# Two of four FFN score banks copied out by ScalarE, and the orders of all engines set anew

### What is the reference?

```python
# cross attention, per sequence
q, k, v = layernorm(x) @ Wq, ctx @ Wk, ctx @ Wv        # 16 heads of 64
attn = softmax(where(tril, q @ k.T / sqrt(64), -1e30))
x = x + tanh(g_xattn) * (concat(attn @ v) @ Wo)
# FFN block on y = layernorm(x)
idx = top_k(y @ w_router, 128)
s = y[idx]
q, k, v = rmsnorm(s, g1) @ W_qkv.T                     # 16 heads of 16
a = softmax(mask(q @ k.T / sqrt(16))) @ v @ W_out.T
h2 = rmsnorm(s + a, g2)
y[idx] = s + a + (silu(h2 @ W1.T) * (h2 @ W2.T)) @ W3.T
out = x + tanh(g_ffn) * y
```

### What was edited?

ScalarE gets a new step, A6c, that copies an FFN score bank from PSUM to SBUF. For banks 2 and 3, VectorE's V6 then reads the copy in place, and `scores` of visit 7 waits for the copy rather than for VectorE. Visit 6 still waits for V6 of banks 0 and 1. The lists of all four compute engines are put in another order: among it, `scores(i, 6)` and `scores(i, 7)` now stand side by side, F7(.., 3) moves from the end of a pass to the start of the next, ahead of `p_T1`, F6 moves ahead of `wo(i, 0, 0)`, and the counts of the filler transposes (`warm`) in the last pass differ.

```diff
@@ TensorE, scores(b, p)
-                elif p >= 6 and b >= 1:
-                    eng.wait_ge(fsm, 16 * (b - 1) + 8 * (p - 5))
+                elif p == 6 and b >= 1:
+                    eng.wait_ge(fsm, 16 * (b - 1) + 8)
+                elif p == 7 and b >= 1:
+                    eng.wait_ge(fcs, 2 * b)
@@ ScalarE, new
+            def A6c(b, r):
+                eng.wait_ge(fsp, b * 4 + r + 1)
+                need(eng, f13, 2, b, 0)
+                eng.activation(sf[:, r, :, :], bkS[:, r, :].rearrange("p (t k) -> p t k", t=4), ACT.Copy).then_inc(fcs, 1)
@@ VectorE, V6(b, r)
-                eng.wait_ge(fsp, b * 4 + r + 1)
-                if r >= 2:
-                    need(eng, f13, 2, b, 0)
+                if r < 2:
+                    eng.wait_ge(fsp, b * 4 + r + 1)
+                else:
+                    eng.wait_ge(fcs, b * 2 + r - 1)
                 for t in range(4):
                     hd = 4 * r + t
-                    eng.tensor_tensor_reduce(sf[:, r, t, :], bkS[:, r, t * P:(t + 1) * P], mask[:, P:2 * P], 1.0, 3e38,
+                    src = bkS[:, r, t * P:(t + 1) * P] if r < 2 else sf[:, r, t, :]
+                    eng.tensor_tensor_reduce(sf[:, r, t, :], src, mask[:, P:2 * P], 1.0, 3e38,
                                              ALU.add, ALU.min, mf[:, hd:hd + 1]).then_inc(fsm, 1)
@@ TensorE, start of a middle pass
             for i in range(1, B - 1):
+                if i > 1:
+                    F7(i - 2, 3)
+                p_T1(i - 1, 3)
                 scores(i, 0)
                 scores(i, 1)
+                if i > 1:
+                    F8(i - 2)
                 pv(i - 1, 6)
                 pv(i - 1, 7)
                 if i > 1:
-                    F8(i - 2)
+                    F10(i - 2)
                 proj(i, 2)
-                if i > 1:
-                    F10(i - 2)
@@ TensorE, second half of a middle pass
+                if i > 1:
+                    F15(i - 2)
                 scores(i, 4)
                 scores(i, 5)
                 pv(i, 2)
                 pv(i, 3)
                 F5(i - 1)
                 proj(i, 6)
+                F6(i - 1)
+                p_T0(i, 4)
+                wo(i, 0, 0)
                 wo(i, 0, 1)
-                p_T0(i, 4)
-                F6(i - 1)
                 p_T0(i, 5)
                 proj(i, 7)
+                prep_Tx(i + 1)
                 p_T1(i, 2)
-                prep_Tx(i + 1)
                 scores(i, 6)
+                scores(i, 7)
                 pv(i, 4)
                 pv(i, 5)
+                prep_Tc(i + 1)
                 F7(i - 1, 0)
-                if i > 1:
-                    F15(i - 2)
-                prep_Tc(i + 1)
-                scores(i, 7)
-                proj(i + 1, 0)
                 F7(i - 1, 1)
                 F7(i - 1, 2)
+                proj(i + 1, 0)
                 v_proj(i + 1, 0, 0)
                 p_T0(i, 6)
                 proj(i + 1, 1)
                 p_T0(i, 7)
                 v_proj(i + 1, 0, 1)
-                p_T1(i, 3)
-                F7(i - 1, 3)
@@ ScalarE, second half of a middle pass
                 exp(i, 4)
                 o_hi_(i, 1)
+                A5(i - 1)
                 exp(i, 5)
-                A5(i - 1)
+                A6c(i - 1, 2)
                 p0_copy(i, 4)
+                A6c(i - 1, 3)
+                A6(i - 1, 0)
                 p0_copy(i, 5)
-                A6(i - 1, 0)
                 A6(i - 1, 1)
@@ TensorE, last pass
-            warm(7, 128, 'p_T0 15 6')
+            warm(3, 128, 'p_T0 15 6')
-            warm(2, 128, 'p_T0 15 7')
+            warm(6, 128, 'p_T1 15 3')
+            warm(38, 128, 'F7 15 0')
+            F7(B - 1, 0)
             F15(B - 2)
-            warm(26, 128, 'F7 15 0')
-            F7(B - 1, 0)
-            warm(8, 128, 'F7 15 1')
+            warm(4, 128, 'F7 15 1')
@@ ScalarE, last pass
                 A5(B - 1)
+                A6c(B - 1, 2)
+                A6c(B - 1, 3)
                 A6(B - 1, 0)
```

More of the change, by code:

```diff
@@ L175, in build @@
                  "xr_in f_x1 fs1 fs2 fs3 fr2 fy fyh fyl fsc fp1 frk frs frs2 fpm fg fpt fptc fxs fms fr3 fp3 fh_hi fh_lo "
-                 "fqk fv fqk_cp fv_cp f5q f5k fqT fkT fsp fsm fex frc fnm fpp fpf fpo fo_hi fo_lo fup fu fm2 fr4 fp11 "
+                 "fqk fv fqk_cp fv_cp f5q f5k fqT fkT fsp fcs fsm fex frc fnm fpp fpf fpo fo_hi fo_lo fup fu fm2 fr4 fp11 "
                  "fh2_hi fh2_lo f12 fe fe3 fgl f13 fg_hi fg_lo fw3 fxp fx_hi fx_lo fsca fky ft1 fot out_d w3z").split()
@@ L181, in build @@
          xr_in, f_x1, fs1, fs2, fs3, fr2, fy, fyh, fyl, fsc, fp1, frk, frs, frs2, fpm, fg, fpt, fptc, fxs, fms, fr3, fp3,
-         fh_hi, fh_lo, fqk, fv, fqk_cp, fv_cp, f5q, f5k, fqT, fkT, fsp, fsm, fex, frc, fnm, fpp, fpf, fpo, fo_hi, fo_lo,
+         fh_hi, fh_lo, fqk, fv, fqk_cp, fv_cp, f5q, f5k, fqT, fkT, fsp, fcs, fsm, fex, frc, fnm, fpp, fpf, fpo, fo_hi, fo_lo,
          fup, fu, fm2, fr4, fp11, fh2_hi, fh2_lo, f12, fe, fe3, fgl, f13, fg_hi, fg_lo, fw3, fxp, fx_hi,
@@ L447, in _ @@
             prep(1)
-            prep_z(1)
             zero_w3_rest()
             normalise(0, 4)
-            normalise(0, 5)
+            prep_z(1)
             for i in range(1, B - 1):
+                normalise(i - 1, 5)
                 if i > 1:
+                    f_norm(i - 2, 0)
+                    f_norm(i - 2, 1)
                     f_norm(i - 2, 2)
@@ L461, in _ @@
                     rms2(i - 2)
+                prep(i + 1)
                 normalise(i, 1)
                 ln2(i - 1)
-                prep(i + 1)
                 y_low(i - 1)
@@ L467, in _ @@
                 normalise(i, 3)
+                rms1(i - 1)
+                prep_z(i + 1)
+                normalise(i, 4)
                 keep_y(i - 1)
[L469 to L474, removed]
+            normalise(B - 2, 5)
+            f_norm(B - 3, 0)
+            f_norm(B - 3, 1)
             f_norm(B - 3, 2)
@@ L486, in _ @@
             rms1(B - 2)
-            keep_y(B - 2)
             normalise(B - 1, 4)
             normalise(B - 1, 5)
+            keep_y(B - 2)
             f_norm(B - 2, 0)
             f_norm(B - 2, 1)
+            normalise(B - 1, 6)
             f_norm(B - 2, 2)
-            normalise(B - 1, 6)
+            f_norm(B - 2, 3)
             normalise(B - 1, 7)
-            f_norm(B - 2, 3)
             rms2(B - 2)
@@ L498, in _ @@
             y_low(B - 1)
+            rms1(B - 1)
             keep_y(B - 1)
-            rms1(B - 1)
             f_norm(B - 1, 0)
@@ L828, in _ @@
             scores(0, 1)
+            v_proj(0, 0, 1)
             proj(0, 2)
-            v_proj(0, 0, 1)
             p_T0(0, 0)
@@ L836, in _ @@
             scores(0, 3)
-            proj(0, 4)
             pv(0, 0)
             pv(0, 1)
+            proj(0, 4)
             weight_unit(0)
@@ L843, in _ @@
             p_T0(0, 2)
+            weight_unit(2)
             proj(0, 5)
-            weight_unit(2)
+            weight_unit(3)
             p_T0(0, 3)
-            weight_unit(3)
+            weight_unit(4)
             p_T1(0, 1)
-            weight_unit(4)
             scores(0, 4)
-            scores(0, 5)
             weight_unit(5)
@@ L854, in _ @@
             weight_unit(6)
[L855 to L858, removed]
             pv(0, 2)
             pv(0, 3)
+            weight_unit(7)
+            scores(0, 5)
+            weight_unit(8)
+            proj(0, 6)
             weight_unit(9)
-            proj(0, 7)
+            wo(0, 0, 0)
             weight_unit(10)
@@ L868, in _ @@
             p_T0(0, 5)
+            proj(0, 7)
             prep_Tx(1)
+            p_T1(0, 2)
             weight_unit(13)
-            p_T1(0, 2)
+            scores(0, 6)
+            weight_unit(14)
             prep_Tc(1)
-            weight_unit(14)
-            scores(0, 6)
             pv(0, 4)
+            pv(0, 5)
             weight_unit(15)
@@ L879, in _ @@
             proj(1, 0)
-            pv(0, 5)
             weight_unit(17)
+            p_T0(0, 6)
             v_proj(1, 0, 0)
@@ L884, in _ @@
             proj(1, 1)
-            p_T0(0, 6)
             weight_unit(19)
@@ L890, in _ @@
             weight_unit(21)
-            p_T1(0, 3)
             for i in range(1, B - 1):
+                if i > 1:
+                    F7(i - 2, 3)
+                p_T1(i - 1, 3)
                 scores(i, 0)
                 scores(i, 1)
+                if i > 1:
+                    F8(i - 2)
                 pv(i - 1, 6)
@@ L927, in _ @@
                 F2(i - 1)
-                p_T0(i, 2)
                 if i > 1:
                     F14(i - 2, 1)
+                p_T0(i, 2)
+                F3(i - 1)
                 proj(i, 5)
-                F3(i - 1)
-                wo(i, 0, 0)
                 p_T0(i, 3)
@@ L965, in _ @@
                 v_proj(i + 1, 0, 1)
-                p_T1(i, 3)
-                F7(i - 1, 3)
+            F7(B - 3, 3)
+            p_T1(B - 2, 3)
```

(277 more changed lines are left out.)

### What does the profiler show before the change?

How to read it: one execution, slowest core, us unless ns; L and a number is a source line. 1 busy time by engine, 2 the same in 40 slices (tenths; PEclk the granted TensorE clock), 3 DMA queues, 4 the chain that set the end, 5 groups by cost and what they waited for, 6 DMA issues and landing times.

```text
span 986.1 us, 24107 instructions
## 1 busy us (share of the span) xinstructions
PE 970.0 (98%) x8599; PEld 867.8 (88%) x8599; DVE 672.3 (68%) x2825; ACT 636.4 (65%) x2179; POOL 419.5 (43%) x766
## 2 busy tenths in 40 slices
PE   7999999999999999999999999999999999999998
PEld 6778898998989898898899889889988989988897
DVE  5866677666777666767766677666677776667663
ACT  5666757567585666848466675756757576585743
POOL 3415445343453544345344344534435444443421
PEclk9999999999999999999999999999999999999999
DMA  8220100101010010101001010010101001000000
GB/s 230 101 62 1 34 1 2 44 2 44 2 44 1 2 45 1 45 1 33 13 2 45 1 45 1 6 40 1 45 1 44 2 1 44 1 23 1 13 1 23
DMA packets 34886, 25.80 MB, mean 26 GB/s; under 512 B 14588, under 2 KB 34512, under 8 KB 34768
## 3 DMA queue, kind: packets, MB, share of 16 engines
q1 hardware_dynamic: 34768, 24.26, 8.2%
HBM read 20.06 MB, written 4.19 MB: 25 GB/s over the span
## 4 chain that ended last, share of the span: by engine, by line
PE 93%; DVE 3%; ACT 2%; POOL 1%; issue 1%; DMA 0%; POOLq 0%; ACTq 0%; DVEq 0%
PE bkQK L514 18%; PE bkW L514 18%; PE bkS L602 10%; PE bkS L514 9%; PE bkO L639 6%; PE bkA L514 4%; PE bkS L751 3%; PE bkO L616 3%; PE bkO L626 3%; PE bkO L617 3%; PE bkO L641 3%; PE bkS L742 2%; PE bkQK L525 2%; PE bkA L761 2%; PE bkS L728 2%; PE bkA L796 1%
## 5 line engine op out<-in xcount | busy, mean ns | idle before, releaser
L427 POOL TENSOR_SCALAR pm<-pm,ri 128x256 f32<-128x256 f32 (+1 forms) x512 | 211.2, 431 | 369.8 <-DVE ri L1441 368.3
L1110 ACT ACTIVATE pm<-pm,mn 128x256 f32<-128x256 f32 (+1 forms) x512 | 225.7, 444 | 53.5 <-DVE mn L1436 53.5
L1436 DVE CUSTOM_DVE_ANT_0 pm<-bkS,mask 128x256 f32<-128x256 f32 (+1 forms) x512 | 149.4, 352 | 15.7 <-PE bkS L602 15.7
L514 PE MATMUL bkQK<-zX,wqX 128*128 128x256 f32 x768 | 120.9, 293 | 0.8 <-DVE zX L1403 0.8
L1086 ACT ACTIVATE p0F<-bkO 128x512 f32<-128x512 f32 x128 | 75.8, 592 | 64.4 <-PE bkO L617 64.4
L602 PE MATMUL bkS<-qkF 64*128 64x256 f32 (+1 forms) x1024 | 111.9, 344 | 1.8 <-DVE qkF L1425 0.8
L514 PE MATMUL bkQK<-cX,wkX 128*128 128x256 f32 x768 | 112.7, 283 | 0.0
L602 PEld LDWEIGHTS bkS<-qkF 64*128 64x128 f32 x1024 | 88.8, 186 | 23.2 <-issue 16.6
L514 PEld LDWEIGHTS bkQK<-zX,wqX 128*128 128x128 f32 x768 | 100.3, 189 | 7.3 <-issue 2.8
L514 PE MATMUL bkW<-wvX,cX 128*128 128x512 f32 x384 | 104.4, 407 | 0.1
L514 PE MATMUL bkW<-woX,oX 128*128 128x256 f32 x768 | 101.7, 285 | 0.0
(11 more groups left out here) (194 smaller groups left out, 1905.7 us busy)
## 6 DMA issues: line engine op xcount, KB each, us to landing
xin<-in_x SPq DMA_DIRECT2D x16, 256.0 KB, 3.0
cin<-in_ctx SPq DMA_DIRECT2D x16, 256.0 KB, 3.5
x<-in_x SPq DMA_DIRECT2D x16, 256.0 KB, 3.7
out<-stage SPq DMA_DIRECT2D x16, 256.0 KB, 2.2
stage<-in_L_ffn_W SPq DMA_DIRECT2D x2, 640.0 KB
raw<-in_L_xattn_Wv SPq DMA_DIRECT2D x4, 256.0 KB, 4.1
raw<-in_L_xattn_Wo SPq DMA_DIRECT2D x4, 256.0 KB, 5.3
stage<-in_L_ffn_W_qkv SPq DMA_DIRECT2D x1, 768.0 KB, 5.7
```

Of the source, the lines that this page charges most:

```text
L427: eng.tensor_scalar(blk[:, o:o + w], blk[:, o:o + w], ri[:, p % 2, j:j + 1], 1.0, ALU.mult, ALU.mult).then_inc(nm, 1)
L514: mm = eng.matmul(dst, lhs(a), rhs(c), start=(start and k == 0), stop=(stop and k == n - 1))
L1110: eng.activation(blk[:, o:o + w], blk[:, o:o + w], ACT.Exp, bias=mn[:, p % 2, j:j + 1], scale=-1.0, accum_out=sm[:, p % 2, j:j + 1]).then_ ...
L1436: eng.tensor_tensor_reduce(blk[:, o:o + w], src, mask[:, 2 * P - w:2 * P], 1.0, 3e38, ALU.add, ALU.min, mn[:, p % 2, j:j + 1]).then_inc(sm ...
```

### How long did it take before?

| | before |
|---|---|
| median of 3 runs (lowest, highest) | 987.89 us (987.88, 988.11) |
| the profiled execution: its time, its span | 987.83 us, 986.1 us |
| TensorE matmul busy | 970.0 us, 98% |
| VectorE, ScalarE, GpSimd busy | 672.3, 636.4, 419.5 us |
| TensorE busy in 0 to 50, 50 to 100, 100 to 150 us | 42.05, 47.41, 49.79 us |
| TensorE busy in 390 to 450 us (of 60.00) | 59.96 us |
| ScalarE busy in 390 to 450 us | 40.16 us |
| TensorE busy in 930 to 950, 950 to 987 us | 19.72, 32.27 us |
| granted TensorE clock | 1.00 (0.98 in 950 to 987 us) |

### What was predicted before the run?

The prediction took TensorE as the bound, its work back to back. From 987.9 us it took 5.2 for tile changes and 0.7 for the opening pair, and added 0.8 at the end: 982.8 us, range 979.5 to 987.5.

### Faster or slower?

Run time went down by 1.2%.

The kernel after takes 976.54 us (median of 4 runs, 976.49 to 976.70), against 988.00 us before (987.88 to 988.54). The ratio is 0.9883, with a 95% interval of 0.9871 to 0.9894: faster by 1.2%. The profiled execution took 976.70 us, its span is 975.0 us. The forecast of 982.8 us had the sign, and its range ended at 979.5 us: the gain was 11.5 us where 5.1 were forecast (987.9 to 982.8).

The account below looks back on a forecast made before the run.

Parts of the forecast that it names:

- the change of tile height: TensorE, middle passes: switching between 128-row and 64-row tiles costs about 0.18 us; visits 6 and 7 together save 5.2 us.
- off it there is nothing to win there: TensorE between 150 and 930 us: busy 59.56 to 59.96 of sixty us, so only time inside its matmuls can move.
- the pair that opens a pass: Pair takes 1.70 us, not 1.51, awaiting a transpose's copy; new order could give up to 2.7 us, counted about 0.7.
- the end: Last batch, ScalarE: two bank copies ahead of the first exponential add about 0.8 us to the chain ending the kernel.
- The start: Start of the kernel, where weights are prepared: counted as unchanged.
- the way to slower: Copies delay FFN exponentials, normalising and transposes; TensorE stalls 0.5 us a pass, about 990 us; slower by over 0.2%: 0.13.

### Why the prediction had the direction and missed the size

**The main cause.** The kernel went from 988.0 to 976.5 us because a middle pass on TensorE became 0.88 us shorter (58.33 to 57.45 us; 14 passes, of which the first gave 0.42): 0.37 us because two 64-row score visits that stood apart now stand together, 0.31 us because a factor made on GpSimd is ready in time, and 0.19 us because a transpose and the score visit that waits for its copy no longer stand next to each other. With the last two causes alone removed from the kernel before, by one pair of steps swapped on GpSimd and one on TensorE, it took 980.70 instead of 987.94 us. The orders did all of it. In these orders the bank copies that name the change gave nothing, and by the traces they cost 0.7 to 0.8 us at the end: with the copies taken out and one late VectorE step moved up, the kernel took 975.87 us, which is not clear of the 976.54 with them. With the copies taken out and that step left late it took 978.63 us, and in its trace TensorE waits 2.3 us for that step once, in the last pass.

**Right: the change of tile height.** The prediction read from the times of groups of matmuls that entering and leaving the 64-row tiles costs 0.37 us, and counted 14 x 0.37 = 5.2 us for score visits 6 and 7 put together. In the trace after these groups are 0.37 us shorter. With another pair of visits in the kernel after taken apart by four matmuls that nobody waits for soon, the kernel took 982.11 instead of 976.54 us, and the pass 0.40 us more.

**The step that failed first: "off it there is nothing to win there".** The prediction took a TensorE that is busy 59.96 of 60 us as one that has nothing to win off it, from a faster signal of another engine, and took nearly all its gain from the tile changes. Two stalls of 0.2 to 0.3 us a pass were in that busy time: a matmul counts as busy until its modelled end, which reaches past the start of the next (an undisturbed pair of visits shows 1.58 us of matmuls, and the next group starts after 1.51), and so the end covers a short wait. One of them was not counted at all. Score visits 4 and 5, side by side, took 1.82 us where 1.51 is the undisturbed size; visit 5 waited for ScalarE, which waited 1.31 us for the factor of the FFN's rmsnorm. That factor stood in GpSimd's list behind the three steps of keep_y (2.4 us), which scale y and add x to it. The change puts the factor ahead of them; the diff above leaves GpSimd's list out. With only this factor moved ahead of keep_y, the kernel before took 983.22 instead of 988.21 us. The rows that tell it were in the trace of before: two score visits of 0.85 and 0.92 us where a pair takes 1.51, 13.4 us of ScalarE's idling put down to that factor between 300 and 900 us, and one row in which TensorE itself waits 0.3 us for the ScalarE copies, in the one pass of 58.63 us.

**The term that was mis-sized: the pair that opens a pass.** The prediction named the stall of 0.19 us in the pair of score visits that opens a pass, and its cause, the ScalarE copy of the transpose just ahead; it made this up to 2.7 us in all, and counted 0.7 of it, "since other signals move as well". It went away whole. With only this transpose moved ahead of four others in the kernel before, it took 985.31 instead of 988.21 us and the pair took 1.51 us. In the kernel after, with the four others in between, the ScalarE copy ends about 0.5 us before the second visit wants the bank. That margin could have been worked out from rows: the four transposes take 0.44 us, the stall was 0.19.

The two stalls together are 14 x 0.31 + 0.3 for the one long pass + 14 x 0.19 = 7.3 us, of which the prediction counted 0.7. These 6.6 us are what made it 6.3 us too high (982.8 against 976.5). Smaller terms run against them: the first middle pass gave 0.3 us less than its two causes (0.42 for 0.68) and began 0.5 us later, while the medians give 0.4 us more gain than the spans (11.5 against 11.1).

**Right: the end.** It was to grow by 0.8 us for two copies ahead of the last FFN's first exponential. From the start of its scores (F6) to the first exponential the kernel after takes 2.22 us instead of 1.53, and from F6 to the end of the span 31.0 us instead of 30.2. The start, counted as unchanged, is 0.47 us later at the first middle pass. That is not clear of scatter: in four traces of kernels with the same start as before, this moment lies between 68.39 and 68.95 us.

**Fallen: the way to slower.** The copies were to delay exponentials and transposes until TensorE stalls. In the middle passes of the new order the copies neither cost nor gave anything: the pass lasts 57.45 us with them and without.

### What carries over to other kernels?

On an engine that shows as full, compare the same group of instructions at all its places in a pass: where one takes 1.70 or 1.82 us and another 1.51, a signal is late or a tile shape changes, and no idle row says so. Follow the late signal back through its producers: here one line moved on GpSimd, busy 43% of the span, was worth 4.6 to 5.0 us. Put matmuls of one tile shape side by side, and put something independent between a step and the one that waits for its copy; and when a change bundles orders with new work, take the new work out by itself before crediting it.

### What did the runs show of the hardware?

- A group of 64-row matmuls that stands by itself among full-height ones costs 0.37 to 0.40 us here, about 0.19 on entering and 0.18 to 0.19 on the group behind. The groups with 16-row tiles show the same behind them: the first transpose after F6 takes 0.26 us instead of 0.11.
- Short waits of TensorE did not show as idle here. Two of them, 0.50 us of a 58.33 us pass, left the busy time of a 60 us stretch at 59.96 us. In the one pass where the first of them was 0.3 us longer (0.6 us in all), a row shows 0.32 us of it.
- Some kernels scatter more than others: 977.66 to 980.68 and 975.48 to 977.66 us without the copies, 981.79 to 983.73 us with the copies and one pair taken apart, against 976.49 to 976.70 us for the kernel after. The longest runs of these three list a granted clock of 0.997 or 0.998, where the others list 0.999 or 1.000. What lowers it was not tried, and as one of the three has the copies, their absence is not shown to be the cause.
